# Chosen experts: one-pass float32r products of split operands in place of FP32 matmuls

## The chip, the cores and the metric

One Trainium2 chip (trn2), of which the program uses one core. The metric is the device time of one execution in microseconds (us). The engines are named as in the profile: PE is TensorE (its weight loads stand apart as PEld), DVE is VectorE, ACT is ScalarE, POOL is GpSimd, SP is SyncE, which here only issues transfers. An engine's name with a q behind it is its sequencer.

## What is computed

The reference is two transformer layers, each of attention and a mixture of experts, on 4096 tokens of 256 features in FP32. The change touches only the last stage but one, the chosen experts of the second layer. Each of 16 experts has picked 512 tokens (its capacity) with a weight for each; for every expert

```
x  = x3[chosen rows]                    # 512 x 256, gathered
h  = gelu(x @ WgT) * (x @ WuT)          # 512 x 1024
y  = (h @ WdT) * weight                 # 512 x 256
acc[chosen rows] += y                   # scattered and added
```

All of it is FP32. A norm over the rows follows and ends the program.

## The kernel before

The program is written by hand, engine by engine, with semaphores; stages follow one another, and `chosen_experts` (from L3402) is the last but one. Its constants: 16 experts (NE), inner width 1024 (FE) in FT = 8 tiles of 128, capacity 512 (CAP) in CT = 4 tiles of 128 tokens, 256 features in KD = 2 halves of 128.

The loop takes two experts in each pass (j = 0 and 1), with a set of weight, input and output buffers for each; the buffers of expert 0's weights are loaded by the stage before (`hold_for_experts` L3082, `load_first_expert` L3089). A list `jobs` (L3426 to L3430) sets the order for all engines: for expert j the tiles f = 1 to 6, each a "g" (gate) and a "u" (up) job; then the "turn" jobs, which transpose the input of the other expert; then tile 7 of expert j, then tile 0 of the other expert; then the "d" (down) jobs, one for each 128 tokens. So the product of tile 7 is taken from PSUM while PE already works on tile 0 of the next expert, and the down product finds its input ready. FIRST names the jobs that are done ahead of the loop.

PE (L3508): g and u are two FP32 matmuls each over 512 tokens, the weights stationary (L3532); d is eight FP32 matmuls over 256 features, 128 tokens of h stationary (L3529); a turn is four transposes (L3526). PSUM has eight banks: two for g, two for u, two for d, two for the turns. A job waits for whoever emptied its bank last.

ACT (L3561) takes the gelu of g from PSUM (L3574) and copies a turned input to SBUF (L3568). DVE (L3594) multiplies gelu and u into h (L3603) and scales the down product by the weights into y (L3608). POOL (L3471) gathers the input of the next expert by index, four indirect transfers of 128 rows (L3485), waiting for the turn that freed the buffer, and scatters y with an add (L3492), one transfer for each 128 tokens; one queue holds both, a scatter of one expert ahead of the gather of the next but one. SP (L3452) loads the weights, 1 MB each for gate, up and down, as soon as PE has used the last tile of the ones before.

The steps of an engine are counted by one semaphore each (`Steps`, L35): mm for PE, act for ACT, dve for DVE. A wait inside the loop is against a count that depends on the pass.

Of the kernel before, what the change touches and what calls it, by code (L numbers as in the profile page):

```python
# [4 lines left out]
F32 = mybir.dt.float32  # L5
BF16 = mybir.dt.bfloat16
# [3075 lines left out]
def hold_for_experts(nc, ctx, scr):  # L3082

    sb = lambda n, shape, dt=F32: ctx.enter_context(nc.sbuf_tensor(n, shape, dt))
    scr["chosen"], scr["chosen_w"] = sb("chosen_rows", [P, NE, CT], I32), sb("chosen_weights", [P, NE, CT])
    scr["first"] = [sb("first_wg", [P, KD, FE]), sb("first_wu", [P, KD, FE]), sb("first_wd", [P, FE // P, D])]


def load_first_expert(sp, io, scr, sem):  # L3089
    for to, name in zip(scr["first"], ("x_WgT", "x_WuT", "x_WdT")):  # L3090
        sp.dma_start(to[:], rows(io[name][0])).then_inc(sem, 16)
# [310 lines left out]
def chosen_experts(nc, io, scr):  # L3402
# [4 lines left out]
    FT = FE // P  # L3407
    with ExitStack() as ctx:
        st = Stage(nc, ctx, "expert", scr)
        first = scr["first"]  # L3410
        wg, wu, wd = [first[0], st.sb("wg1", [P, KD, FE])], [first[1], st.sb("wu1", [P, KD, FE])], [first[2], st.sb("wd1", [P, FT, D])]
# [3 lines left out]
        xg = [st.sb(f"xg{j}", [P, CT, D]) for j in range(2)]  # L3415
        xT = [st.sb(f"xT{j}", [P, KD, CAP]) for j in range(2)]
        gel = [st.sb(f"gelu{f}", [P, CAP]) for f in range(2)]
        h = [st.sb(f"h{j}", [P, FT, CAP]) for j in range(2)]
        y = [st.sb(f"y{j}", [P, CT, D]) for j in range(2)]
        bank = [st.ps(f"bank{i}", [P, CAP]) for i in range(8)]  # L3420
        BANK = {"g": lambda f: f % 2, "u": lambda f: 2 + f % 2, "d": lambda t: 4 + t % 2, "turn": lambda m: 6 + m}
        bank_of = lambda job: BANK[job[1]](job[2])
        turns = lambda j: [(j, "turn", m) for m in range(KD)]
        start_of = lambda j: [(j, "g", 0), (j, "u", 0)]
        FIRST = turns(0) + start_of(0)
        jobs = []  # L3426
        for j in range(2):
            jobs += [(j, k, f) for f in range(1, FT - 1) for k in ("g", "u")]
            jobs += turns(1 - j) + [(j, "g", FT - 1), (j, "u", FT - 1)] + start_of(1 - j)
            jobs += [(j, "d", a) for a in range(CT)]  # L3430
        LAST_D = [x for x in jobs if x[0] == 1 and x[1] == "d"]
        lag = lambda x: int(x in FIRST)
        spot = lambda steps: steps.names.index(next(x for x in FIRST if x in steps.names))
        mm = st.steps("mm", jobs)
# [419 lines left out]
```

## Time and profile before

| | |
|---|---|
| time, median of 3 runs | 3829.77 us (3819.88 to 3830.26) |
| span of the profiled execution, first to last instruction | 3822.2 us |
| total time of the profiled execution | not given beside its span |
| PE busy over the span | 3455.0 us (90%) |
| DVE, ACT, POOL busy | 2243.5 (59%), 1519.7 (40%), 1546.8 (40%) |
| stage of the chosen experts | from about 3100 to 3784 us |

The page of a profile gives the busy time of each engine, the span in 40 equal slices with the busy share in tenths, transfers, the chain of waits, and the costliest groups of instructions by line. A busy PE is not PE at its peak: the records of matmuls overlap, since each is shown with its way through the array, so the pace of a stream is read from the starts and not from the durations. An FP32 matmul stands as two records.

### The profile page before, as it was taken

Reading aid. Unit: us, or ns where it says so; the run is one execution under the profiler, and the core shown is the slowest. Engines: PE = TensorE matmul, PEld = TensorE weight load, DVE = VectorE, ACT = ScalarE, POOL = GpSimd, SP = SyncE. Lnnn points to the kernel's source line nnn. Section 1 sums busy time; section 2 is a strip of 40 time slices with the busy share of each in tenths; the row PEclk is TensorE's granted clock in tenths of the full one; section 3 lists DMA queues with packets and bytes.
Section 4 is the critical chain, followed back from the end, with each engine's and each line's share of the span. In section 5 each row is a group of like instructions: output and inputs, shape, how many; then the busy total and the mean of one; then the engine's idle time right before and its main releaser. Section 6 shows DMA issues by size and latency. Waiting matters only on the chain. (4 is left out here: it accounts for less than half of the span.)

```text
span 3822.2 us, 55181 instructions
## 1 busy us (share of the span) xinstructions
PE 3455.0 (90%) x19410; PEld 1676.5 (44%) x19490; DVE 2243.5 (59%) x3821; ACT 1519.7 (40%) x2300; POOL 1546.8 (40%) x1396
## 2 busy tenths in 40 slices
PE   8989999998999999999789677687889989999995
PEld 3322222222333343333545465444654655566553
DVE  3679999995666336664732479877867521111112
ACT  2357777775444324444223347112652211111112
POOL 3232222223887407887246331244642222222221
PEclk9989999999999999999889866898999999999998
DMA  8833222321111260120522422454541123333333
GB/s 212 226 106 77 64 65 70 80 60 48 44 45 63 82 220 23 45 88 24 184 74 86 145 93 78 160 121 122 171 156 33 34 86 103 92 110 96 102 88 99
DMA packets 314137, 370.57 MB, mean 97 GB/s; under 512 B 56434, under 2 KB 244868, under 8 KB 312900
## 3 DMA queue, kind: packets, MB, share of 16 engines
q1 hardware_dynamic: 268436, 304.79, 25.4%
q0 software_dynamic: 34592, 54.08, 6.9%
q10 hardware_dynamic: 10896, 8.92, 0.8%
q8 instruction: 126, 2.06, 0.2%
q14 instruction: 87, 0.71, 0.1%
HBM read 227.76 MB, written 127.27 MB: 93 GB/s over the span
## 5 line engine op out<-in xcount | busy, mean ns | idle before, releaser
L718 DVE TENSOR_REDUCE heads_mx<-modulated_ring 128x1 f32<-128x512 f32 x976 | 628.1, 684 | 34.8 <-PE modulated_ring L635 28.9
L708 ACT ACTIVATE modulated_probs<-modulated_scores 128x1024 f32<-128x1024 f32 x512 | 496.1, 1021 | 141.9 <-PE modulated_scores L656 141.8
L3603 DVE TENSOR_TENSOR expert_h<-expert_gelu,expert_bank 128x512 f32<-128x512 f32 x128 | 88.0, 688 | 390.1 <-PE expert_bank L3532 381.8
L3574 ACT ACTIVATE expert_gelu<-expert_bank 128x512 f32<-128x512 f32 x128 | 76.4, 597 | 548.3 <-PE expert_bank L3532 545.4
L3492 POOL DMA_INDIRECT scratch_acc<-expert_y,expert_idx x64 | 100.7, 1573 | 428.2 <-DVE expert_y L3608 404.4
L1180 POOL TENSOR_TENSOR causal_total<-causal_total,causal_probs 128x1024 f32<-128x1024 f32 x96 | 227.2, 2366 | 59.2 <-ACT causal_probs L1087 51.8
L1180 POOL TENSOR_TENSOR meta_total<-meta_total,meta_probs 128x1024 f32<-128x1024 f32 x96 | 227.2, 2366 | 58.8 <-ACT meta_probs L1087 51.4
L1109 DVE TENSOR_REDUCE meta_mx<-meta_maxima 128x2 f32<-128x1024 f32 x120 | 146.9, 1224 | 117.7 <-PE meta_maxima L974 117.1
L1109 DVE TENSOR_REDUCE causal_mx<-causal_maxima 128x2 f32<-128x1024 f32 x120 | 146.9, 1224 | 117.4 <-PE causal_maxima L974 116.9
L1087 ACT ACTIVATE causal_probs<-causal_scores 128x1024 f32<-128x1024 f32 x128 | 131.1, 1024 | 143.8 <-PE causal_scores L1000 140.9
L1087 ACT ACTIVATE meta_probs<-meta_scores 128x1024 f32<-128x1024 f32 x128 | 131.0, 1024 | 142.2 <-PE meta_scores L1000 139.2
L665 PE MATMUL modulated_acc<-modulated_probs,modulated_v 128*32 128x512 f32 x1280 | 170.5, 605 | 0.0
L656 PE MATMUL modulated_scores<-modulated_q,modulated_k 128*128 128x512 bf16 x590 | 158.4, 382 | 4.8 <-issue 3.2
L1670 PE MATMUL top_ups<-top_wgu,top_xT 128*128 x284 | 140.2, 616 | 1.9 <-ACT top_xT L1718 1.9
L3608 DVE TENSOR_SCALAR expert_y<-expert_bank,chosen_weights 128x256 f32<-128x256 f32 x64 | 31.0, 484 | 188.5 <-PE expert_bank L3529 188.5
L635 PE MATMUL modulated_ring<-modulated_k,modulated_q 64*128 64x512 bf16 x640 | 126.4, 389 | 9.0 <-DMA modulated_v<-scratch_v 5.8
L1127 DVE RECIPROCAL last_pair_inv<-last_pair_sums 128x128 f32<-128x128 f32 x120 | 111.6, 939 | 32.5 <-ACT last_pair_sums L1058 32.5
L635 PEld LDWEIGHTS modulated_ring<-modulated_k,modulated_q 64*128 64x128 bf16 x640 | 31.0, 92 | 213.6 <-DVE heads_mx L718 186.3
L3532 PE MATMUL expert_bank<-expert_xT,first_wg 128*128 128x512 f32 x256 | 122.3, 600 | 2.6 <-DVEq L64 1.6
L3532 PE MATMUL expert_bank<-expert_xT,expert_wg 128*128 128x512 f32 x256 | 120.4, 592 | 1.0 <-DVE expert_h L3603 1.0
L3532 PE MATMUL expert_bank<-expert_xT,first_wu 128*128 128x512 f32 x256 | 120.4, 592 | 0.0
L3532 PE MATMUL expert_bank<-expert_xT,expert_wu 128*128 128x512 f32 x256 | 120.3, 592 | 0.0
(576 smaller groups left out, 7386.6 us busy)
## 6 DMA issues: line engine op xcount, KB each, us to landing
scratch_v<-proj_v SPq DMA_DIRECT2D x8, 1024.0 KB, 6.6
ahead_ctx<-scratch_ctx SPq DMA_DIRECT2D x16, 512.0 KB, 5.8
scratch_M<-steps_snap SPq DMA_DIRECT2D x16, 512.0 KB, 3.2
chunk_raw_v<-scratch_v SPq DMA_DIRECT2D x64, 128.0 KB, 2.8
chunk_mem<-scratch_M SPq DMA_DIRECT2D x32, 256.0 KB, 2.9
first_wg<-x_WgT SPq DMA_DIRECT2D x8, 1024.0 KB, 4.9
first_wu<-x_WuT SPq DMA_DIRECT2D x8, 1024.0 KB, 7.0
first_wd<-x_WdT SPq DMA_DIRECT2D x8, 1024.0 KB, 6.8
```

Source lines behind the costliest of these rows:

```text
L635: nc.tensor.matmul(ring[bank_of["max", 4 * m + j]][:], qs[s][first(j), place(j), t * P:(t + 1) * P], ks[s][first(j), place(j), keys * CH:( ...
L656: last = nc.tensor.matmul(sc[i][:, x, :], ks[s][:, o, t * P:(t + 1) * P], qs[s][:, o, half * CH:(half + 1) * CH], start=True, stop=True)
L665: last = nc.tensor.matmul(acc[32 * j:32 * j + 32, :], vs[g % SLOTS][:, t, j, :], probs[u % NPROBS][j // 2][:, j % 2, :], start=(t == 0), s ...
L708: nc.scalar.activation(probs[u % NPROBS][i][:], sc[i][:], ACT.Exp, scale=SCALE).then_inc(s_exp, 1)
L718: V.tensor_reduce(mx[h % 2][:, x // 2, 1 - j % 2, j // 2, x % 2:x % 2 + 1], ring[bank_of["max", 4 * m + j]][:], AX.X, ALU.max).then_inc(s_ ...
L1087: nc.scalar.activation(probs[u % NPROBS][:], sc[u % 2][:], ACT.Exp, scale=SCALE).then_inc(s_exp, 1)
L1109: V.tensor_reduce(mx[g % 2][:, x // 2, :, x % 2], maxima_at(m)[:], AX.X, ALU.max).then_inc(s_red, 1)
L1127: V.reciprocal(inv[:, cols], sums[:, cols]).then_inc(s_inv, 1)
L1180: G.tensor_tensor(total[g % 2][:], total[g % 2][:], probs[u % NPROBS][:], ALU.add).then_inc(s_add, 1)
L1670: last = nc.tensor.matmul(ups[i % 2][:], xT[i % 2][:, kd, :], wgu[:, kd, bass.ds(e, 1), :].rearrange("p e n -> p (e n)"), start=(kd == 0), ...
L3492: added[j].done(G.indirect_dma_start(out=scr["acc"], out_offset=bass.IndirectOffsetOnAxis(ap=idx[j][a][:], axis=0), in_=y[j][:, a, :], in_ ...
L3532: last = nc.tensor.matmul(out[:], (wg if kind == "g" else wu)[j][:, kd, m * P:(m + 1) * P], xT[j][:, kd, :], start=(kd == 0), stop=(kd == ...
```

## The change

Each FP32 operand of a matmul is split into a high part, rounded to float32r, and a low part, the rest, also float32r. A product of two operands is then three one-pass float32r matmuls into the same bank: high by high, high by low, low by high. Only the transposes stay FP32.

The splits are made in the loop. A "spot" is a place in the order: a tile (j, f), the turns, or the down product; the order of the spots is that of the jobs before. In the spot of tile n, ACT does the gelu of n, the high part of the weights of tile n + 2 (w: gate and up together, 512 columns, into one of four slots), for tiles 1 to 7 the high part of a piece of the down weights (wd), and the high part of h (h). DVE does the low part of the weights of tile n + 2 (w_low), the product of gelu and u (u, now into a buffer of its own), wd_low and h_low. In the turns ACT makes the high part of the turned input and DVE the low part from PSUM (x_low). Gate and up weights now lie in one buffer wgu. PE waits for the low parts, SP's loads wait for DVE's last w_low and wd_low instead of PE. The down weights have one split buffer for both experts.

```diff
+F32R = mybir.dt.float32r
...
+    WSLOTS, AHEAD = 4, 2
...
+        w_high, w_low = ([st.sb(f"{n}{k}", [P, 2, KD, P], F32R) for k in range(WSLOTS)] for n in ("w_high", "w_low"))
+        wd_high, wd_low = (st.sb(n, [P, FT, D], F32R) for n in ("wd_high", "wd_low"))
...
+        x_high, x_low = (two(n, [P, KD, CAP], F32R) for n in ("x_high", "x_low"))
+        gel, product = two("gelu", [P, CAP]), two("product", [P, CAP])
+        h_high, h_low = (two(n, [P, FT, CAP], F32R) for n in ("h_high", "h_low"))
...
+        for j in range(2):
+            spots += [(j, f) for f in range(1, FT - 1)] + [("turns", 1 - j), (j, FT - 1), (1 - j, 0), ("down", j)]
...
+            if spot[0] == "turns":
+                x = [(spot[1], m) for m in range(KD)]
+                pe_names += [("turn", *n) for n in x]
+                act_names += [("turn", *n) for n in x]
+                dve_names += [("x_low", *n) for n in x]
+            elif spot[0] == "down":
+                pe_names += [("d", spot[1], a) for a in range(CT)]
+                dve_names += [("y", spot[1], a) for a in range(CT)]
+            else:
+                pe_names += [("g", *spot), ("u", *spot)]
+                act_names += [("g", *spot), ahead_of(spot)] + [("wd", *spot)] * (spot[1] > 0) + [("h", *spot)]
+                dve_names += [("w_low", *after(*spot, AHEAD)), ("u", *spot)] + [("wd_low", *spot)] * (spot[1] > 0) + [("h_low", *spot)]
...
-                mm.wait(sp, i, (j, "u", FT - 1), back=1)
...
+                dve_s.wait(sp, i, ("w_low", j, FT - 1), back=1)
...
-                mm.wait(sp, i, (j, "d", CT - 1), back=1)
+                dve_s.wait(sp, i, ("wd_low", j, FT - 1), back=1)
...
+                if kind == "g":
+                    wait_for(pe, dve_s, i, ("w_low", j, m), name)
+                    if m == 0:
+                        wait_for(pe, dve_s, i, ("x_low", j, KD - 1), name)
+                    if not leading:
+                        wait_for(pe, act_s, i, ("g", *after(j, m, -2)), name)
+                if kind == "u" and not leading:
+                    wait_for(pe, dve_s, i, ("u", *after(j, m, -2)), name)
+                if kind in ("g", "u"):
+                    of, k = int(kind == "u"), number(j, m) % WSLOTS
+                    for kd in range(KD):
+                        products = ((w_high[k], x_high[j]), (w_high[k], x_low[j]), (w_low[k], x_high[j]))
+                        for n, (w, x) in enumerate(products):
+                            last = nc.tensor.matmul(bank[2 * of + m % 2][:], w[:, of, kd, :], x[:, kd, :], start=(kd == 0 and n == 0), stop=(kd == KD - 1 and n == 2))
+                if kind == "d":
+                    if m == 0:
+                        wait_for(pe, dve_s, i, ("h_low", j, FT - 1), name)
...
+                        products = ((h_high[j], wd_high), (h_high[j], wd_low), (h_low[j], wd_high))
+                        for n, (h, w) in enumerate(products):
+                            last = nc.tensor.matmul(bank[4 + m % 2][:, 0:D], h[:, f, toks], w[:, f, :], start=(f == 0 and n == 0), stop=(f == FT - 1 and n == 2))
...
+                if kind == "w":
...
+                    ins = copy(w_high[number(j, m) % WSLOTS][:], of_tile(wgu[j], m))
...
+                if kind == "h":
+                    wait_for(act, dve_s, i, ("u", j, m), name)
...
+                    ins = copy(h_high[j][:, m, :], product[m % 2][:])
...
+            rest = lambda out, whole, high: nc.vector.tensor_tensor(out, whole, high.bitcast(F32), ALU.subtract)
...
+                if kind == "w_low":
+                    k = number(j, m) % WSLOTS
+                    wait_for(dve, act_s, i, ("w", j, m), name)
+                    ins = rest(w_low[k][:], of_tile(wgu[j], m), w_high[k][:])
```

## Rows read from the trace of the kernel before

**Rows 1.** The page: busy tenths of PE in 40 equal slices of the span.

```profile
PE   8989999998999999999789677687889989999995
```

**Rows 2.** Busy time in one expert: stretch, us, engines (instructions), granted clock, DMA share, GB/s.

```profile
3341.76:3383.91 42.15, 42.15 (x137) 25.14 (x136) 7.44 (x12) 5.86 (x10) 10.75 (x12) 1.00 0.36 100
```

**Rows 3.** PE's instructions in order of time, one expert: start, us, engine, line, tiles.

```profile
3341.76 1.04 PE L3526 MATMUL expert_bank<-expert_ident,expert_xg 128*128 128x128 f32 x8
3342.63 1.88 PE L3532 MATMUL expert_bank<-expert_xT,expert_wg 128*128 128x512 f32 x4
3344.35 1.88 PE L3532 MATMUL expert_bank<-expert_xT,expert_wu 128*128 128x512 f32 x4
...
3349.50 13.98 PE L3529 MATMUL expert_bank<-expert_wd,expert_h 128*128 128x256 f32 x64
3363.31 1.88 PE L3532 MATMUL expert_bank<-expert_xT,first_wg 128*128 128x512 f32 x4
```

**Rows 4.** PE in order of time, first attention: four one-pass bf16 matmuls, merged.

```profile
238.62 1.03 PE L656 MATMUL modulated_scores<-heads_q,heads_k 128*128 128x512 bf16 x4
```

**Rows 5.** Weight loads in order of time, with matmuls of 8 columns, and with transposes beside.

```profile
1827.17 0.19 PEld L1436 LDWEIGHTS close_bank_out<-close_wr,close_newT 128*128 128x128 f32 x1 [0.24 <-issue]
1827.60 1.75 PEld L1436 LDWEIGHTS close_bank_out<-close_wr,close_newT 128*128 128x128 f32 x15 [0.24 <-issue]
...
3341.76 0.80 PEld L3526 LDWEIGHTS expert_bank<-expert_ident,expert_xg 128*128 128x128 f32 x7 [0.29 <-issue]
```

**Rows 6.** ACT's instructions in order of time, same expert as rows 3.

```profile
3342.47 1.09 ACT L3568 ACTIVATE expert_xT<-expert_bank 128x512 f32<-128x512 f32 x2 [1.56 <-PE expert_bank L3526]
3344.63 0.60 ACT L3574 ACTIVATE expert_gelu<-expert_bank 128x512 f32<-128x512 f32 x1 [1.07 <-PE expert_bank L3532]
```

**Rows 7.** ACT and DVE in order of time in the first projections, where values are split.

```profile
121.67 0.63 ACT L381 ACTIVATE proj_k_part<-proj_k_full 128x512 bf16<-128x512 f32 x1
122.21 0.35 ACT L356 ACTIVATE proj_gate<-proj_bank,proj_modb 128x128 f32<-128x128 f32 x1
122.33 0.69 DVE L430 TENSOR_TENSOR proj_k_rest<-proj_k_full,proj_k_part 128x512 f32<-128x512 f32 x1 [0.20 <-ACT proj_k_part L381]
122.94 0.79 DVE L435 CAST proj_k_part<-proj_k_rest 128x512 bf16<-128x512 f32 x2
```

**Rows 8.** The page, costliest groups by line: busy us, mean ns | idle before, releaser.

```profile
L3603 DVE TENSOR_TENSOR expert_h<-expert_gelu,expert_bank 128x512 f32<-128x512 f32 x128 | 88.0, 688 | 390.1 <-PE expert_bank L3532 381.8
...
L656 PE MATMUL modulated_scores<-modulated_q,modulated_k 128*128 128x512 bf16 x590 | 158.4, 382 | 4.8 <-issue 3.2
```

**Rows 9.** Busy time and granted clock of stretches that begin with a stop of PE.

```profile
46.90:54.30 7.40, 5.04 (x28) 2.40 (x28) 3.85 (x8) 3.05 (x5) 3.61 (x7) 1.00 0.87 251
...
2864.70:2872.10 7.40, 5.01 (x16) 2.40 (x16) 4.85 (x11) 2.15 (x3) 1.99 (x2) 0.77 0.00 0
...
2982.60:2990.40 7.80, 5.01 (x29) 4.27 (x29) 4.98 (x7) 0.77 (x2) 0.00 (x0) 0.81 0.00 0
...
3108.70:3115.30 6.60, 5.03 (x13) 2.39 (x13) 1.37 (x2) 0.60 (x1) 0.00 (x0) 1.00 0.77 266
```

**Rows 10.** PE's first instruction after those stops, idle time before it in brackets.

```profile
49.31 0.64 PE L336 MATMUL proj_bank<-proj_xT,proj_wg 128*32 128x128 f32 x16 [2.35 <-DMA proj_xT<-hT]
...
2867.12 0.38 PE L3237 MATMUL choose_cnt<-choose_reach,choose_ones 128*128 128x128 bf16 x4 [2.39 <-DVE choose_reach L3334]
...
2985.41 1.20 PE L3299 MATMUL choose_pre<-choose_values,choose_hot 128*128 128x20 bf16 x16 [2.79 <-DVE choose_hot L3393]
...
3110.28 1.98 PE L3532 MATMUL expert_bank<-expert_xT,first_wg 128*128 128x512 f32 x4 [1.57 <-DVEq L64]
```

**Rows 11.** One line's instructions: duration ns min/median/max, first and last start.

```profile
L3529 PE MATMUL expert_bank<-first_wd,expert_h x512: 379/379/379, 3138.7 to 3742.5; 128*128 128x256 f32 x171
```

**Rows 12.** POOL in order of time after the down product of rows 3.

```profile
3371.02 0.54 POOL L3482 COPY expert_idx<-chosen_rows 128x1 int32 x4 [4.58 <-PE expert_bank L3532]
...
3376.18 0.95 POOL L3485 DMA_INDIRECT expert_xg<-scratch_x,expert_idx  x1 [0.30 <-issue]
```

More of the change, by code:

```diff
@@ L3432, in chosen_experts @@
-        lag = lambda x: int(x in FIRST)
-        spot = lambda steps: steps.names.index(next(x for x in FIRST if x in steps.names))
-        mm = st.steps("mm", jobs)
-        act_s = st.steps("act", [x for x in jobs if x[1] in ("g", "turn")])
-        dve_s = st.steps("dve", [x for x in jobs if x[1] in ("u", "d")])
-        taken = lambda job: act_s if job[1] in ("g", "turn") else dve_s
+        xg = two("xg", [P, CT, D])
+        x_high, x_low = (two(n, [P, KD, CAP], F32R) for n in ("x_high", "x_low"))
@@ new lines, in chosen_experts, with spot_of @@
+        wd_rows = {f: slice(f if f > 1 else 0, f + 1) for f in range(1, FT)}
+        ahead_of = lambda spot: ("w", *after(*spot, AHEAD))
+        def spot_of(name):
+            kind, j, m = name
+            if kind in ("w", "w_low"):
+                return spots.index(after(j, m, -AHEAD))
+            if kind in ("turn", "x_low"):
+                return spots.index(("turns", j))
+            if kind in ("d", "y"):
+                return spots.index(("down", j))
+            return spots.index((j, m))
@@ L3438, in chosen_experts @@
+        mm, act_s, dve_s = st.steps("mm", pe_names), st.steps("act", act_names), st.steps("dve", dve_names)
+        FIRST = {(x, 0, m) for x in ("turn", "x_low") for m in range(KD)} | {(x, 0, f) for x in ("w", "w_low") for f in range(AHEAD + 1)}
+        FIRST |= {(x, 0, 0) for x in ("g", "u", "h", "h_low")}
+        of_next = lambda name: int(name in FIRST)
         loaded = [st.moves(f"loaded{j}", 3) for j in range(2)]
@@ L3509, in _, with work @@
             pe.wait_ge(s_made, 2)
-            def work(i, job, e, ahead):
-                j, kind, m = job
-                out = bank[bank_of(job)]
-                if (kind, m) == ("turn", 0):
-                    gathered[j].wait(pe, e)
-                if (kind, m) == ("g", 0):
-                    act_s.wait(pe, i, (j, "turn", KD - 1))
-                    loaded[j].wait(pe, e)
-                if (kind, m) == ("d", 0):
-                    dve_s.wait(pe, i, (j, "u", FT - 1))
-                if not ahead:
-                    before, back = user_before(jobs, bank_of, jobs.index(job))
-                    taken(before).wait(pe, i, before, back)
+            def work(i, name, leading):
+                kind, j, m = name
@@ L3550, in _ @@
[L3550 to L3558 removed]
+                        last = nc.tensor.transpose(bank[6 + m][:, a * P:(a + 1) * P], xg[j][:, a, m * P:(m + 1) * P], ident[:])
@@ L3560, in _, with work @@
+                mm.done(last, name)
+            lead(pe, mm, work)
+            with pe.Fori(0, I_ - 1) as i:
+                for name in pe_names:
+                    work(i, name, False)
+            finish(pe, mm, work)
+        of_tile = lambda a, m: a[:, :, :, m * P:(m + 1) * P]
         @block.scalar
         def _(act):
-            def work(i, job, ahead):
-                j, kind, m = job
+            copy = lambda out, src: nc.scalar.activation(out, src, ACT.Copy)
+            def work(i, name, leading):
+                kind, j, m = name
```

203 lines of the change are left out of this document (99 added, 104 removed).

## The prediction

> **What bounds the kernel now.** I read the 40 slices first: TensorE (PE) is at nine tenths in nearly all of the last quarter [rows 1], part of which is the stage that the change rewrites (from about 3100 us on). Then the busy time over one expert: of 42.15 us PE is busy 42.15 at full clock, VectorE (DVE) 7.44 and ScalarE (ACT) 5.86 [rows 2]. The stage is PE, and nothing else. Then the order of PE's work in that expert: one gate or up tile is 4 records in 1.72 us (the start of one to the start of the next), so a tile pair takes 3.44; the eight transposes 0.87; the down product 13.8 for 64 records [rows 3]. Eight pairs, the transposes and the down product are 27.5 + 0.9 + 13.8 = 42.2, the whole period.
>
> A record of 512 columns thus starts every 0.430 us, one of 256 every 0.216. One-pass bf16 matmuls of 512 columns last 0.38 each [rows 8] and four of them 1.03, so one starts every (1.03 - 0.38)/3 = 0.217 [rows 4]. So each FP32 record is two passes, and an FP32 product, which is two records, is four.
>
> **What the change takes from PE.** Three one-pass products replace four passes. No row shows a float32r matmul. Low end: one pass, 0.216 for 512 columns [rows 4]. High end: the two passes of an FP32 record, 0.430 and 0.216 [rows 3]. I take the low end: the passes of FP32 data stream four-byte columns at exactly the bf16 rate, so the width costs nothing. For the down product of 256 columns a pass is 0.108, and there the weight load could decide. Loads of 128 FP32 columns that have almost nothing to hide behind come every (1.75 - 0.19)/14 = 0.111, and with one pass of 128 columns beside each no slower, seven in 0.80 with the last one's own length [rows 5]; so a load runs beside a matmul and costs 0.111 alone. I take 0.111 there.
>
> Per expert: a spot (gate and up of one tile, now 12 matmuls) 12 x 0.216 = 2.59 instead of 3.44; the down product 96 x 0.111 = 10.7 instead of 13.8; transposes unchanged. PE alone would need 8 x 2.59 + 0.9 + 10.7 = 32.3 us instead of 42.15.
>
> The Trainium skill (FP8 and Floating Point Precision, TensorE Precision Notes) says that true FP32 takes four passes and that a reduced FP32 mode reads four bytes and truncates; no run here shows the second yet. The Trainium skill (TensorE: Matmul & The Clock Gate, Back-to-back issue gap) puts a sustained stream at about 131 ns for 512 columns; the trace disagrees, its bf16 stream takes 0.217 [rows 4]. By the page a spot would be an estimated 1.57 us, PE would wait longer for the same splits, and the time would come out about 16 us lower than my sum; I go by the row.
>
> **What it adds, and where that lies.** Per spot, ACT gets two copies of 512 (w, h) and half of one (wd) beside the gelu; DVE gets two subtractions of 512 (w_low, h_low) and half of one beside the product. Prices: gelu 0.60, and 0.49 from one ACT instruction's start to the next (two in 1.09) [rows 6]; an ACT split copy 0.63, next start 0.54; a DVE subtraction 0.69, next start 0.61; a hand-over between the two 0.03 (copy ends 122.30, subtraction starts 122.33) [rows 7]; the product u 0.69 [rows 8]. Half a copy is an estimated 0.3. ACT is then busy about 1.9 of a spot, DVE about 2.1. By busy time alone both would hide under 2.59. They don't, because of the order in which each queue holds them.
>
> ACT runs gelu(n), w(n+2), wd(n), h(n); DVE runs w_low(n+2), u(n), wd_low(n), h_low(n). DVE's u(n) stands behind w_low(n+2), which waits for ACT's w(n+2), which stands behind gelu(n); ACT's h(n) waits for u(n); and gelu(n+1) stands behind h(n). That is a ring, once per spot [rows 6 to 8]: gelu to w 0.49, w 0.63 and hand-over 0.03, w_low to u 0.61, u 0.69 and hand-over 0.03, h to the next gelu 0.54, together **3.02 us**. PE's 2.59 is shorter. wd, wd_low and h_low fit into the ring's gaps and cost nothing: ACT has 0.8 us between w and h free for 0.3 of wd, and h_low ends 0.4 before the next w_low is due. If that cover goes, wd's 0.3 comes on top of each of seven spots.
>
> Now one expert, from PE's start of spot 1 (time 0) after a down product, when the splits are caught up. The first gelu starts at 1.57 (six matmuls, the last one's 0.38 instead of 0.216 [rows 8], and 0.12 to ACT, as from 3342.63 + 1.88 to 3344.63 [rows 3, 6]). Then the ring: gelu(6) at 1.57 + 5 x 3.02 = 16.7. PE needs w_low(n) for spot n and the banks of spot n-2; both come in time (w_low(6) at 12.5, PE's spot 6 at 12.95). PE ends spot 6 at 15.5, the transposes at 16.4 and spot 7 at 19.0. ACT does h(6) at 19.15, then two copies of the turned input, and gelu(7) at 20.7; DVE does h_low(6), two x_low, the second until 21.8. PE's spot 0 of the next expert needs that x_low, so **PE stands from 19.0 to 21.8**. Spot 7's splits (w_low, u, h, h_low: 3.8 after gelu(7)) end at 24.6, and the down product needs them. At full clock PE would end spot 0 at 24.4.
>
> What does a stop of 2.8 us do to the clock? After stops of 2.39 and 2.79 the granted clock of the next stretch is 0.77 and 0.81, between 2.4 and 1.2 GHz; after 1.57 it stays at 1.00, and once after 2.35 too [rows 9, 10]. 0.23 of 7.4 us is 1.7 us of work lost. I take the loss, as the nearest rows do, and 0 as the other end. Then spot 0 ends at 21.8 + 2.6 + 1.7 = 26.1, the down product at 36.8.
>
> **Sum.** 42.15 - 36.8 = 5.35 us per expert. 15 such periods: 80. The last down product: 3.1. The first expert: it starts 0.4 later (x_low behind the copies) and its first spot is shorter at half clock, its down product at about 3134.2 instead of 3138.7 [rows 11]: 4.5. The last expert has no turn and no spot 0, so no stop: 1. Together **89 us**.
>
> **Costed at nothing.** The gather of the next input: GpSimd (POOL) starts its copies 7.7 us after the down product, held by the scatters, and ends the last gather at 13.8 [rows 3, 12]; with an estimated 2 us to land that is 15.7, and PE now wants it at 15.5 instead of 20.6. The turned input isn't used by ACT before 19.7, so about 2.7 us of cover is left; more lag than that counts fully. The weight loads on the SP queue now wait for DVE's last w_low and wd_low instead of PE, nothing but loads is queued behind them there, and they have some 30 us until the next use; the 16 DMA engines are at 0.36 [rows 2]. POOL's scatters still wait for the same y, and DVE's y stand behind spot 0's splits, which end within the down product's first tile or soon after.
>
> The profile's span is 3822.2 us; the profiled execution's own total is not given, but the span lies 7.6 under the median of 3829.8, between the two ends of the runs. Taken off the median: 3829.8 - 89 = **3741**.
>
> **Rivals.**
> The clock holds (chance 0.18): the same ring, no loss, the down product starts at 24.6, the period is 35.3, 23 us less: 3718. For it: the one stop of 2.35 that cost nothing. Against: the other two.
> PE alone (0.10): the ring is under 2.59, because ACT or DVE run closer together than these rows. Period 32.3, saved 158: 3672. Against: each step of the ring has its row.
> A longer ring (0.12): the waits inside the loop add, say, 0.3 to 0.4 us per spot. Each 0.1 costs about 0.6 to 0.7 per expert: 6 steps of 0.35 are 2.1, so 34 us more: 3775. With a ring of about 3.9 the stage would be where it was.
> Slower, weight loads that do not hide (0.08): if a float32r load doesn't run beside the matmul before it, each of the 192 products of an expert takes its 0.111 on top; 8 x 12 x 0.327 + 0.9 + 96 x 0.219 = 53.3, so 11.1 x 16 = 178 more: 4008. It decides from (42.15 - 32.3)/192 = 0.05 us of exposed load. Against: the FP32 loads hide [rows 5].
> The change does not do what it says (0.04): a float32r product takes the two passes of a record. 96 x 0.430 + 0.9 + 96 x 0.216 = 62.9 per expert, 332 more: 4162.
>
> **How the numbers follow.** The forecast (ring bound, clock lost) has 0.48. Its own spread, 0.1 on the ring and 0 to 1.7 on the clock, is 3715 to 3765. PE alone below and the longer ring above are taken into the range: 3668 to 3785; the two slow cases and what is left, together under 0.2, stay out. About 0.3%, 11 us, can be told from no change here. Faster 0.86, same 0.03, slower 0.11.
>
> **What would show it.** Right: in the middle experts PE has one stop of some 2 to 4 us per expert just ahead of a gate tile, released by DVE's x_low, none of note elsewhere but ahead of the down product; ACT's gelus stand 3.0 apart, not 2.6; DVE's u starts one subtraction after w_low and not at PE's end; the granted clock dips after the stop; the period is about 36.8 and the down product about 10.7. Wrong: PE without stops (PE alone); one-pass matmuls farther apart than 0.22, or weight loads with idle PE beside them (the slow rivals); PE stopped ahead of the transposes by the gather's DMA (its cover was too small); the down product far from 10.7 (the load's price).

## The result, and the profile after

The kernel after the change takes 3732.08 us (median; 3730.27 to 3737.97) against 3826.93 (3819.88 to 3830.26) before: ratio 0.9753, 95% interval 0.974 to 0.9766, so 94.9 us less where 89 were forecast. The span of the profiled execution goes from 3822.2 to 3729.7 us, 92.5 less; the times from the trace below are of these two executions.

Busy time of the kernel after in three stretches, in the columns of [rows 2]: one expert from its spot 1 to the next expert's, the stretch with the stop, the down product.

```profile
3330.15:3366.33 36.18, 34.54 (x202) 30.21 (x201) 21.61 (x37) 16.53 (x33) 11.40 (x13) 1.00 0.42 116
3349.90:3356.90 7.00, 5.36 (x32) 4.37 (x31) 5.51 (x10) 4.54 (x9) 0.00 (x0) 1.00 0.67 249
3354.79:3366.33 11.54, 11.54 (x97) 11.54 (x97) 3.44 (x6) 0.71 (x2) 4.50 (x3) 1.00 0.46 112
```

An expert is 36.18 us instead of 42.15 [rows 2]; from the down product at 3138.04 to the one at 3643.69 are 14 periods of 36.12 on average. DVE has gone from 7.44 to 21.61 us busy and ACT from 5.86 to 16.53. PE stands idle for 36.18 - 34.54 = 1.64 us of an expert. The granted clock is 1.00 in all three rows, that of the stop included.

PE in order of time, the same expert: answers to [rows 3].

```profile
3346.51 1.04 PE L3574 MATMUL expert_bank<-expert_ident,expert_xg 128*128 128x128 f32 x8
...
3349.92 0.39 PE L3588 MATMUL expert_bank<-expert_x_high,expert_w_low 128*128 128x512 f32 x1
3351.94 0.49 PE L3588 MATMUL expert_bank<-expert_x_high,expert_w_high 128*128 128x512 f32 x1 [1.64 <-ACT expert_w_high L3613]
...
3354.79 0.31 PE L3600 MATMUL expert_bank<-expert_wd_high,expert_h_high 128*128 128x256 f32 x1
3354.93 0.28 PE L3600 MATMUL expert_bank<-expert_wd_low,expert_h_high 128*128 128x256 f32 x1
3355.05 0.28 PE L3600 MATMUL expert_bank<-expert_wd_high,expert_h_low 128*128 128x256 f32 x1
```

A float32r product is one record, not two: 96 for the gate and up tiles of an expert, 96 for its down product. One of 512 columns starts every 0.227 us (six spots from 3330.15 to the transposes at 3346.51 are 72 of them in 16.36), one of 256 every 0.120 (3354.93 to 3355.05, and 96 of them in 11.54). A spot is 2.73 us, the down product 11.54. The one stop stands ahead of spot 0 of the next expert.

ACT and DVE in order of time: one turn of the ring in the middle of the expert, and what precedes the stop.

```profile
3334.83 0.58 ACT L3632 ACTIVATE expert_gelu<-expert_bank 128x512 f32<-128x512 f32 x1
...
3335.31 0.62 ACT L3613 ACTIVATE expert_w_high<-first_wgu 128x512 fp32r<-128x512 f32 x1
...
3335.96 0.69 DVE L3652 TENSOR_TENSOR expert_w_low<-first_wgu,expert_w_high 128x512 fp32r<-128x512 f32 x1 [0.32 <-ACT expert_w_high L3613]
3336.57 0.68 DVE L3668 TENSOR_TENSOR expert_product<-expert_gelu,expert_bank 128x512 f32<-128x512 f32 x1
...
3337.29 0.63 ACT L3613 ACTIVATE expert_h_high<-expert_product 128x512 fp32r<-128x512 f32 x1 [1.05 <-DVE expert_product L3668]
3337.83 0.58 ACT L3632 ACTIVATE expert_gelu<-expert_bank 128x512 f32<-128x512 f32 x1
...
3349.80 1.07 ACT L3613 ACTIVATE expert_x_high<-expert_bank 128x512 fp32r<-128x512 f32 x2
...
3350.53 1.28 DVE L3652 TENSOR_TENSOR expert_x_low<-expert_bank,expert_x_high 128x512 fp32r<-128x512 f32 x2
...
3353.89 0.69 DVE L3652 TENSOR_TENSOR expert_h_low<-expert_product,expert_h_high 128x512 fp32r<-128x512 f32 x1 [0.36 <-ACT expert_h_high L3613]
```

The gelus are 3.00 apart. Between them lie, in order, w_high at 0.48, w_low at 1.13, the product at 1.74, h_high at 2.46: the ring, hop by hop. The second x_low ends at 3351.81, and PE starts spot 0 at 3351.94. The bracket of that matmul names an ACT split of that moment, but for spot 0 the program has PE wait for the low weights of its own tile, for x_low and for the gelu of tile 6 only, and of these x_low comes last, 0.13 ahead of PE. In two of the runs below the bracket names x_low itself, and PE starts the same 0.13 behind it.

What PE waited for from 3110 to 3690 us, in total, times, longest:

```profile
PE expert_bank L3588 <- ACT expert_w_high L3613: 22.6, 14, 1.6
...
PE expert_bank L3588 <- DVE expert_x_low L3652: 1.5, 1, 1.5
```

Fourteen stops of 1.6 us at most and one of 1.5, one ahead of each spot 0, and little else: the three entries left out are single stops in the first and the last expert, 3.7 us together. The longest of them, 2.33 ahead of the last down product, comes back below.

### The profile page after: what moved, and what is told of

It is laid out like the page before. It is cut to its first block and busy times, and to the rows that moved or that the text cites. A ratio compares the mean times of both kernels' runs of the same rounds, so it can differ in the third digit from the quotient of the medians.

```text
span 3729.7 us, 58940 instructions
## 1 busy us (share of the span) xinstructions
PE 3346.2 (90%) x20514; PEld 1760.2 (47%) x20514; DVE 2468.7 (66%) x4221; ACT 1691.2 (45%) x2668; POOL 1557.3 (42%) x1396
## 5 line engine op out<-in xcount | busy, mean ns | idle before, releaser
L719 DVE TENSOR_REDUCE heads_mx<-modulated_ring 128x1 f32<-128x512 f32 x976 | 627.9, 683 | 36.8 <-PE modulated_ring L636 30.8
L3588 PE MATMUL expert_bank<-expert_x_high,expert_w_high 128*128 128x512 f32 x512 | 203.5, 398 | 27.0 <-ACT expert_w_high L3613 22.6
L3588 PE MATMUL expert_bank<-expert_x_high,expert_w_low 128*128 128x512 f32 x512 | 200.3, 391 | 0.0
L3588 PE MATMUL expert_bank<-expert_x_low,expert_w_high 128*128 128x512 f32 x512 | 200.2, 391 | 0.0
L657 PE MATMUL modulated_scores<-modulated_q,modulated_k 128*128 128x512 bf16 x640 | 166.1, 382 | 0.0
L3600 PE MATMUL expert_bank<-expert_wd_high,expert_h_high 128*128 128x256 f32 x512 | 145.9, 285 | 2.3 <-DVEq L65 2.3
L3600 PE MATMUL expert_bank<-expert_wd_low,expert_h_high 128*128 128x256 f32 x512 | 145.5, 284 | 0.0
L3600 PE MATMUL expert_bank<-expert_wd_high,expert_h_low 128*128 128x256 f32 x512 | 145.5, 284 | 0.0
L3613 ACT ACTIVATE expert_h_high<-expert_product 128x512 fp32r<-128x512 f32 x128 | 81.0, 633 | 135.2 <-DVE expert_product L3668 135.2
```

What stands on the lines that cost most here:

```text
L657: last = nc.tensor.matmul(sc[i][:, x, :], ks[s][:, o, t * P:(t + 1) * P], qs[s][:, o, half * CH:(half + 1) * CH], start=True, stop=True)
L719: V.tensor_reduce(mx[h % 2][:, x // 2, 1 - j % 2, j // 2, x % 2:x % 2 + 1], ring[bank_of["max", 4 * m + j]][:], AX.X, ALU.max).then_inc(s_ ...
L3588: last = nc.tensor.matmul(bank[2 * of + m % 2][:], w[:, of, kd, :], x[:, kd, :], start=(kd == 0 and n == 0), stop=(kd == KD - 1 and n == 2))
L3600: last = nc.tensor.matmul(bank[4 + m % 2][:, 0:D], h[:, f, toks], w[:, f, :], start=(f == 0 and n == 0), stop=(f == FT - 1 and n == 2))
```

## The experiments

The theory at this point: the period is the ring (w_low ahead of u on DVE) plus the stop that it makes ahead of spot 0; PE's one-pass matmuls cost 0.010 to 0.012 us more than the bf16 pace, which shortened the stop and so kept the clock. The rivals: it is the sum of DVE's and ACT's work and not its order; the passes are dear for another reason (the weight loads); the gather or the transfers set the end.

### The ring: order against amount

```diff
-                dve_names += [("w_low", *after(*spot, AHEAD)), ("u", *spot)] + ...
+                dve_names += [("u", *spot), ("w_low", *after(*spot, AHEAD))] + ...
```

DVE takes the product ahead of the low part of the weights. Not one instruction is added or left out.

> DVE's list has the product u(n) ahead of w_low(n+2) in each spot; nothing else is changed. Ring theory (u behind w_low, h behind u, the next gelu behind h make a ring of 3.0 us a spot, x_low comes 21.8 us into the expert, PE stops 1.6 us for it): without w_low the ring is 2.4, shorter than PE's 2.72 a spot, so the gelus stand 2.72 apart, the stop ahead of spot 0 goes (under 0.3 left), and the expert takes PE's own 8 x 2.72 + 0.9 + 11.5 = 34.2 instead of 36.15: 16 x 1.95 = 31 us less than the changed kernel, about 3701. Rival (PE's passes set the period and the stop of 1.6 comes from the transposes, the gather or the load of weights): the stop stays, 3732.

Measured: 3709.89 us (3703.07 to 3713.62), ratio to before 0.9684 (0.9666 to 0.9701). PE and ACT in order of time: the start of spot 0, which had the stop of 1.64 before it, and two gelus.

```profile
3380.46 0.49 PE L3588 MATMUL expert_bank<-expert_x_high,expert_w_high 128*128 128x512 f32 x1 [0.16 <-DVE expert_x_low L3652]
```

```profile
3364.56 0.58 ACT L3632 ACTIVATE expert_gelu<-expert_bank 128x512 f32<-128x512 f32 x1
...
3367.28 0.58 ACT L3632 ACTIVATE expert_gelu<-expert_bank 128x512 f32<-128x512 f32 x1
```

The gelus follow PE, 2.6 to 2.8 apart (2.72 in the rows shown), and the stop is down to 0.2 us at most; the period is 34.66 instead of 36.12. So it is the order. The 9 us over the ring's expectation have two visible parts: the period is 34.66 and not 34.2 (15 times 0.45 is 7), and the stage began 3.6 us later in this execution (first transposes at 3107.64, in the change at 3104.03).

The other way round: one more subtraction of 512 columns into a spare tile on DVE, once ahead of w_low, inside the ring, and once ahead of wd_low, outside it.

```diff
                 if kind == "w_low":
...
+                    rest(spare[:], of_tile(wgu[j], m), w_high[k][:])
                     ins = rest(w_low[k][:], of_tile(wgu[j], m), w_high[k][:])
```

> One more subtraction of 512 (into a tile that nobody reads) on DVE in every spot, ahead of w_low. Ring theory: each step of the ring grows by 0.61, the gelus stand 3.61 apart, x_low comes 6 x 0.61 = 3.7 later, PE stops about 5.3 us for it, and the period is 39.8 at full clock, 41.5 if the clock is lost: time 3790 to 3817. Rival (PE's passes): DVE is busy 21.6 of 36.15 us, the extra 4.9 fit, 3732.

```diff
                 if kind == "wd_low":
                     wait_for(dve, act_s, i, ("wd", j, m), name)
+                    nc.vector.tensor_tensor(spare[m % 2][:], wd[j][:, 0:2, :], wd[j][:, 0:2, :], ALU.subtract)
```

> One more subtraction of 512 of the same price (into tiles that nobody reads) on DVE in the seven spots with wd_low, ahead of wd_low and behind the product u. Ring theory: DVE there waits 0.36 us for ACT's h and 0.31 later for the next w, together 0.67 against 0.61, so the ring stays at 3.0 to 3.05 and the time at 3732 to 3740. Rival (DVE's busy time as such sets the pace): as with the extra one ahead of w_low, some 16 x 3.7 = 59 us more.

Measured: 3809.43 inside, 3739.32 outside (one time each; the change 3730.27 to 3737.97). The same subtraction, 0.69 us long, costs some 77 us in one place, where all eight spots of an expert have it, and some 7 in the other, where seven have it. ACT with the extra inside the ring, two gelus, 3.59 apart, and PE with its stops there:

```profile
3331.76 0.58 ACT L3633 ACTIVATE expert_gelu<-expert_bank 128x512 f32<-128x512 f32 x1
3335.35 0.58 ACT L3633 ACTIVATE expert_gelu<-expert_bank 128x512 f32<-128x512 f32 x1
```

```profile
3330.72 0.49 PE L3589 MATMUL expert_bank<-expert_x_high,expert_w_high 128*128 128x512 f32 x1 [0.57 <-DVE expert_w_low L3653]
3341.10 0.49 PE L3589 MATMUL expert_bank<-expert_x_high,expert_w_high 128*128 128x512 f32 x1 [3.76 <-ACT expert_w_high L3614]
```

The ring grows by the one subtraction, 0.60 from start to start; the stop ahead of spot 0 grows to 3.76, and the ring now also holds PE up by its w_low. Outside the ring the gelus stay 3.00 apart and 12 of 15 periods are 34.3 to 36.6. The other three are 37.5 to 37.9: the stop is 1.79 or 1.80 there, and the clock falls after it; in the other middle experts it is 1.75 to 1.81, and the clock holds. In the first expert, ahead of these periods, a stop of 1.82 cost the clock as well. Busy time and granted clock of one such stretch:

```profile
3354.50:3361.50 7.00, 5.21 (x18) 4.18 (x18) 5.90 (x11) 3.75 (x8) 0.00 (x0) 0.76 0.58 219
```

### What the passes cost, and what the clock does

All split tiles in bfloat16 instead of float32r, so that the low and high parts keep fewer digits; the order of the work stays.

```diff
-        w_high, w_low = ([st.sb(f"{n}{k}", [P, 2, KD, P], F32R) for k in range(WSLOTS)] ...
+        w_high, w_low = ([st.sb(f"{n}{k}", [P, 2, KD, P], BF16) for k in range(WSLOTS)] ...
```

> All split parts are bfloat16 instead of float32r, so a part keeps fewer digits; same instructions, same order. Pace of the passes: if the 0.227 and 0.120 us of the changed kernel (one pass of 512 or 256 columns is 0.213 or 0.107, so 0.013 more for each matmul) belong to the four-byte operands, bf16 takes 0.217 and 0.110 as before, a spot 2.60, the down product 10.6; if they belong to the three-product pattern, they stay. Ring theory: the split instructions cost the same, so x_low still comes at 21.8, and PE's stop grows to about 2.6 us: then either the clock is lost as my prediction had it (1.7 us, period about 36.7, time about 3741) or it holds (period 35.2 to 35.3, time about 3717). Rival (PE's passes alone set the period): 8 x 2.60 + 0.9 + 10.6 = 32.3 plus the stop of 1.6, time about 3695.

Measured: 3722.51 us (3720.65 to 3731.19), ratio 0.973 (0.9713 to 0.9747), between its two main cases, and the trace shows why. PE after the stop of two different experts, one fence each, and the two stretches with the granted clock:

```profile
3348.61 0.39 PE L3588 MATMUL expert_bank<-expert_x_high,expert_w_high 128*128 128x512 bf16 x1 [2.52 <-ACT expert_w_high L3613]
3348.83 0.38 PE L3588 MATMUL expert_bank<-expert_x_low,expert_w_high 128*128 128x512 bf16 x1
```

```profile
3383.47 0.39 PE L3588 MATMUL expert_bank<-expert_x_high,expert_w_high 128*128 128x512 bf16 x1 [2.44 <-ACT expert_w_high L3613]
...
3384.34 0.63 PE L3588 MATMUL expert_bank<-expert_x_low,expert_w_high 128*128 128x512 bf16 x1
3384.76 0.63 PE L3588 MATMUL expert_bank<-expert_x_high,expert_w_low 128*128 128x512 bf16 x1
...
3387.75 0.28 PE L3600 MATMUL expert_bank<-expert_wd_high,expert_h_high 128*128 128x256 bf16 x1
```

```profile
3345.50:3352.50 7.00, 4.48 (x26) 2.21 (x25) 5.88 (x11) 4.54 (x9) 0.00 (x0) 1.00 0.66 261
3380.50:3387.80 7.30, 4.64 (x15) 1.70 (x15) 5.49 (x10) 4.66 (x9) 0.00 (x0) 0.77 0.71 261
```

The bf16 matmuls start every 0.216 to 0.217 us (512 columns) and 0.110 (256), within 0.001 of the figures that the prediction had taken for float32r. With them the stop is 2.4 to 2.5 us, near the forecast 2.8, and the clock loss is there, in 6 of the 14 middle periods: matmuls 0.42 apart, which is 1.2 GHz, until spot 0 is done or nearly so. Those six periods average 36.22 us, the other eight 34.97. Two of the eight (35.18 and 35.30) begin with a down product that was still slow at its start; the remaining six average 34.88, and counted against these one loss is worth some 1.5 us, where the prediction had put 1.7 on every expert. The length of the stop does not decide: of the two shown, the longer (2.52) keeps the clock and the shorter (2.44) loses it.

The Trainium skill (TensorE: Matmul & The Clock Gate, the section "Wait — 56ns, not 53.3ns?") gives the pace of a warm stream as the columns at 2.4 GHz and about 2.5 ns: an estimated 216 and 109 ns. The bf16 rows agree; the float32r rows, 227 and 120, lie 11 ns over both.

Is this surplus the weight load? Loads last 188 to 192 ns with float32r and 98 with bf16. The down product in halves of 128 columns, with all else as in the change, asks what the load alone costs:

```diff
-                    for f in range(FT):
-                        products = ((h_high[j], wd_high), (h_high[j], wd_low), (h_low[j], wd_high))
-                        for n, (h, w) in enumerate(products):
+                    for half, f, n in [(a, b, c) for a in range(2) for b in range(FT) for c in range(3)]:
+                        h, w = ((h_high[j], wd_high), (h_high[j], wd_low), (h_low[j], wd_high))[n]
+                        cols = slice(half * P, (half + 1) * P)
...
```

> The down product alone is done in halves of 128 columns, so that it has 192 matmuls for an expert instead of 96, with the same products. It tells why a one-pass matmul of 256 columns starts every 0.120 us and not every 0.108. Theory A (a weight load paces it, about 0.111 to 0.120 for any matmul this short): 192 x 0.120 = 23.0 us, 11.5 more for each of 16 experts: 3732 + 184 = 3916. Theory B (columns at 0.108 for 256, and about 0.012 for each matmul whatever its size): 192 x (0.054 + 0.012) = 12.7, 1.2 more for an expert: about 3750. Something between the two would be a price of its own for short matmuls.

Measured: 3907.52 us (one time). PE in its down product:

```profile
3369.86 0.27 PE L3600 MATMUL expert_bank<-expert_wd_high,expert_h_high 128*128 128x128 f32 x1
...
3370.86 0.28 PE L3600 MATMUL expert_bank<-expert_wd_high,expert_h_high 128*128 128x128 f32 x1
```

Nine of them in 1.00: one every 0.111 us, the pace of [rows 5], whatever the columns. 192 times 0.111 is 21.3 us instead of 11.5, and the period went from 36.12 to 46.05. So the load's floor is 0.111, as the prediction had it, and theory A holds with 0.111 instead of 0.120. But at 256 columns the change's 0.120 lies above this floor, and at 512 columns the floor is far away: there it is the columns and 10 to 12 ns more for each matmul, which the load's floor doesn't explain. What these are stays open.

One down product of this run is far longer, the last, after a stop of 2.31 us:

```profile
3827.50:3866.20 38.70, 38.67 (x192) 38.68 (x192) 1.45 (x3) 0.00 (x0) 4.64 (x3) 0.53 0.09 11
```

Its matmuls start 0.111 apart for the first 2.5 us and 0.213 from there to the end, at half the clock. So some 16 of the 175 us that this run takes more than the change are this, and the 16 down products themselves are some 9.9 each.

### Less work for PE

The third product (low weights by high input) is left out of the gate and up tiles, so their result is less exact; the splits are still made.

```diff
-                        products = ((w_high[k], x_high[j]), (w_high[k], x_low[j]), (w_low[k], x_high[j]))
+                        products = ((w_high[k], x_high[j]), (w_high[k], x_low[j]))
```

> Leaves out the third product of gate and up (low weights by high input), so a spot is 8 matmuls, 1.82 us; all splits are still made. Ring theory: x_low still comes at about 21.8, so PE's stop grows from 1.6 to about 8 us and the saving of 7 spots is given back; spot 0 ends 21.8 + 1.8 = 23.6 at full clock, h_low of tile 7 at 24.6 then holds the down product; period 36.1, and up to 38 with the clock lost after the long stop: 3731 to 3760. Rival (PE's passes): 8 x 0.91 = 7.3 us an expert less, 3615.

Measured: 3741.69 us (one time), that is some 10 us slower than the change with 32 matmuls less for every expert. PE in order of time, its stops in one expert:

```profile
3338.89 0.49 PE L3588 MATMUL expert_bank<-expert_x_high,expert_w_high 128*128 128x512 f32 x1 [0.55 <-DVE expert_w_low L3652]
...
3344.87 0.49 PE L3588 MATMUL expert_bank<-expert_x_high,expert_w_high 128*128 128x512 f32 x1 [0.87 <-DVE expert_w_low L3652]
3347.53 1.09 PE L3574 MATMUL expert_bank<-expert_ident,expert_xg 128*128 128x128 f32 x8 [0.54 <-DMA expert_xg<-scratch_x,expert_idx]
3354.04 0.79 PE L3588 MATMUL expert_bank<-expert_x_high,expert_w_high 128*128 128x512 f32 x1 [3.58 <-ACT expert_w_high L3613]
```

From the fourth spot on the starts are the ring's 2.99 apart, and PE waits ahead of each of these three gates (0.55, 0.89 and 0.87); ahead of the transposes it waits 0.54 for the gather, and after a stop of 3.58 ahead of spot 0 the clock is down, as the granted clock of that stretch shows:

```profile
3351.00:3358.00 7.00, 3.96 (x10) 3.19 (x11) 5.56 (x10) 4.66 (x9) 0.00 (x0) 0.67 0.69 260
```

The expectation had put the whole loss into one stop of some 8 us; the waits come to 6.4 together, spread over five places. The rest is the prediction's mechanism, and the time lies in the range expected: a shorter pass turned into longer waiting, and the longest stop into a slower clock.

### The gather's cover

The prediction had counted 2.7 us of cover for the gather of the next input. One kernel keeps the change's gate and up part and does the down product as before, in FP32 and without its splits:

```diff
-                act_names += [("g", *spot), ahead_of(spot)] + [("wd", *spot)] * (spot[1] > 0) + [("h", *spot)]
+                act_names += [("g", *spot), ahead_of(spot)]
...
-                dve_s.wait(sp, i, ("wd_low", j, FT - 1), back=1)
+                mm.wait(sp, i, ("d", j, CT - 1), back=1)
...
+                        last = nc.tensor.matmul(bank[4 + m % 2][:, 0:D], h[j][:, f, toks], wd[j][:, f, :], start=(f == 0), stop=(f == FT - 1))
```

> Gate and up as in the changed kernel, the down product as before: FP32, 64 records, no wd, wd_low, h and h_low; DVE writes the product straight into h. Ring theory: gelu(n+1) no longer stands behind h(n), so there is no ring, PE never stops, and the expert takes 8 x 2.72 + 0.9 + 13.8 = 36.5, against 36.15 with all splits: 3732 + 16 x 0.35 = 3738, so the split of the down product brings almost nothing as long as the ring stands. Rival (each part saves its own passes): the down product's saving of 13.8 - 11.5 = 2.3 us an expert is lost, 3732 + 37 = 3769.

Measured: 3755.72 us (3740.37 to 3764.43), ratio 0.981 (0.9777 to 0.9842). In most experts PE is busy throughout: without the ring it is bound by itself, at 36.5 us. But in four PE stops ahead of the transposes, for 3.45 to 3.70 us, and the period is 41.6 to 42.0; four times some 5.3 are 21 us, so that without these stops an estimated 3734 would be left, near the expected 3738. In a fifth, the last, it stops for 0.51. Busy time of an undisturbed expert, then PE in a disturbed one:

```profile
3296.25:3332.73 36.48, 36.48 (x171) 31.00 (x169) 13.46 (x22) 10.05 (x18) 11.26 (x12) 1.00 0.43 115
```

```profile
3389.62 1.35 PE L3573 MATMUL expert_bank<-expert_ident,expert_xg 128*128 128x128 f32 x8 [3.70 <-DMA expert_xg<-scratch_x,expert_idx]
```

POOL and SP in order of time before that stop, the last piece of the gather and the next transfer of weights:

```profile
3383.50 1.13 POOL L3539 DMA_INDIRECT expert_xg<-scratch_x,expert_idx  x1 [0.30 <-issue]
```

```profile
3384.01 0.38 SPq L3515 DMA_DIRECT2D expert_wgu<-x_WgT  x1
```

The down product had ended at 3369.24, so the last piece went out 14.26 us behind it and 0.5 ahead of 2 MB of weights. In the four experts with a long stop it goes out at 14.24 to 14.26, in the others at 13.0 to 13.4, and there is no stop. The fifth is telling: its piece goes out at 14.18, but no weights follow any more, and the stop is 0.51. So late and ahead of the weights it costs 3.5 us and more; as late without them, by this one case, half a microsecond. In the change it goes out at 10.8 to 11.6 (3377.15 against 3366.33 here) and no stop of this kind occurs. What makes it earlier there? One difference is the load of the down weights, which the change issues before the down product instead of behind it. Only that load put back:

```diff
                 dve_s.wait(sp, i, ("wd_low", j, FT - 1), back=1)
+                mm.wait(sp, i, ("d", j, CT - 1), back=1)
```

> The full change, but the load of the next down weights waits for the end of PE's down product again, as in the kernel before; in the change it goes about 12 us earlier. Theory (that transfer shares the DMA engines with POOL's scatters, holds them, and with them the copies and the gather of the next input): POOL's copies start about 7.9 us after the end of the down product instead of 5.6, the last gather is issued at about 14.6 instead of 12.2, where the gate and up weights of the next expert start to load, and PE stops for the gather ahead of the transposes in some experts, by up to 3.7 us: 3735 to 3765. Rival (what was seen with the down product left in FP32 has to do with its other order of work, not with this load): copies at 5.6 as in the change, no stop ahead of the transposes, 3732.

Measured: 3731.96 us (one time). POOL in order of time, the first of the copies ahead of the gather and the last piece, of the change, and then of this kernel, whose down product ended at 3366.73:

```profile
3371.97 1.07 POOL L3537 COPY expert_idx<-chosen_rows 128x1 int32 x4 [2.51 <-PE expert_bank L3588]
...
3377.15 1.40 POOL L3540 DMA_INDIRECT expert_xg<-scratch_x,expert_idx  x1 [0.30 <-issue]
```

```profile
3373.99 0.54 POOL L3538 COPY expert_idx<-chosen_rows 128x1 int32 x4 [4.12 <-PE expert_bank L3589]
...
3379.26 0.95 POOL L3541 DMA_INDIRECT expert_xg<-scratch_x,expert_idx  x1 [0.30 <-issue]
```

Half of the theory holds: the copies come 7.1 to 8.2 us behind the down product instead of 5.6 to 6.1, the last piece 12.5 to 13.6. But no stop of note follows (in the expert with 13.6 PE is idle for 0.04 us), and the time is the change's: the cover was larger than the 1.0 to 2.7 us that this load takes of it. The change's early load is a gain that nothing needed; the last 0.6 us and more that tipped the FP32 kernel come from elsewhere, and what it is was not tried by itself.

### The version that beats both

bf16 parts and the product ahead of w_low, the first two edits together; again with fewer digits in the parts than the change keeps.

> Bfloat16 parts and the product u(n) ahead of w_low(n+2) on DVE, both edits together. If the pace belongs to the four-byte operands and the ring to the order, both gains stand: PE alone, 8 x 2.60 + 0.9 + 10.7 + 0.4 that were left over with u first = 32.8 an expert, 3710 - 16 x 1.85 = 3680, less if the splits are still in time for the faster PE. If DVE (busy 21.6 of each expert) or ACT no longer keep up with spots of 2.60, stops come back ahead of spot 0 or of the gates, and it gets no lower than 3700.

Measured: 3674.72 us (3672.74 to 3680.43), ratio 0.9605 (0.9588 to 0.9622). One expert's busy time:

```profile
3331.68:3364.24 32.56, 32.09 (x199) 19.62 (x201) 20.97 (x37) 16.61 (x34) 10.95 (x12) 1.00 0.46 129
```

The period is 32.55 in 13 of the 14 middle periods and 32.34 in the last, the stop ahead of spot 0 is 0.3 us, and the clock holds there. With the ring out of the way bf16 parts bring 35 us (3674.72 against 3709.89); with the ring in place they had brought 10 (3722.51 against 3732.08), and the stops took the rest. Of the parts in float32r, the version with u first (3709.89) is the best.

## Why the prediction was right, and where it was not

PE in order of time at the ends of the stage, of the kernel before and then of the change:

```profile
3100.12 1.97 PE L3526 MATMUL expert_bank<-expert_ident,expert_xg 128*128 128x128 f32 x8 [13.47 <-DMA expert_xg<-scratch_x,expert_idx]
...
3728.90 13.98 PE L3529 MATMUL expert_bank<-first_wd,expert_h 128*128 128x256 f32 x64
...
3769.35 14.05 PE L3529 MATMUL expert_bank<-expert_wd,expert_h 128*128 128x256 f32 x64 [1.17 <-DVEq L64]
```

```profile
3104.03 1.97 PE L3574 MATMUL expert_bank<-expert_ident,expert_xg 128*128 128x128 f32 x8 [14.72 <-DMA expert_xg<-scratch_x,expert_idx]
```

The last down product of the change, and the granted clock of its first 4 us:

```profile
3677.52 0.39 PE L3600 MATMUL expert_bank<-expert_wd_high,expert_h_high 128*128 128x256 f32 x1 [2.33 <-DVEq L65]
```

```profile
3677.50:3681.50 4.00, 3.98 (x20) 3.98 (x21) 0.00 (x0) 0.00 (x0) 0.00 (x0) 0.57 0.02 4
```

With these, the end of that product at 3690.78, the down products of the change at 3138.04 and 3643.69, and the one before at 3138.7 [rows 11], the sum term by term between the two profiled executions:

| term | forecast | measured |
|---|---|---|
| 14 middle periods | 14 x 5.35 = 74.9 | 14 x (42.15 - 36.12) = 84.4 |
| last expert | 5.35 + 1 = 6.4 | 40.45 - 33.83 = 6.6 |
| last down product, first start to last end | 3.1 | 14.05 - 13.26 = 0.8 |
| first expert, transposes to down product | 4.5 | 38.60 - 34.01 = 4.6 |
| start of the stage | not in it | 3100.12 to 3104.03: -3.9 |
| from its end to the end of the program | not in it | 38.8 to 39.0: -0.2 |
| sum | 89 | 92.3 (spans: 92.5) |

The sign and the size came out, and the time lies in the range. Two errors in opposite directions stand behind the middle periods, and that they nearly cancel is luck.

**The price of a one-pass matmul failed.** The prediction took the low end, "the passes of FP32 data stream four-byte columns at exactly the bf16 rate, so the width costs nothing". They cost 0.227 and 0.120 instead of 0.216 and 0.111: a spot 2.73 instead of 2.59, the down product 11.54 instead of 10.7. With bf16 parts the figures taken are the ones measured, so the error is in the data type alone. Passes farther apart than 0.22 are one of the prediction's own signs of being wrong. For the down product it had reasoned that the load decides; the load's floor is 0.111 as it said, but the float32r matmul is above it.

**The stop and the clock failed with it.** PE comes to spot 0 later (3349.92 + 0.23 = 3350.15, that is 20.0 instead of 19.0), while x_low lets it go when it was forecast (21.8). The stop is then 1.64 (1.8 counted from the pace, as the forecast was) and not 2.8, and the clock stays at 1.00 in all middle experts, as after the nearest stop among the rows, 1.57 and no loss [rows 10]. So the stop of 2 to 4 us and the dip of the clock, which were to show it right, are both missing there. "I take the loss, as the nearest rows do" rested on a stop that wasn't there. The period is 0.8 (down product) + 0.25 (spot 0) longer and 1.7 (clock) shorter than forecast, 0.65 less together: 36.12 instead of 36.8. The rival in which the clock holds had that step right, but at 35.3 a period it carries the same mispriced passes. And where the passes cost what the prediction took, with bf16 parts, the loss came in 6 of 14 periods only, and the time was 3722.51: dearer passes and a clock that held happened to add up to nearly the forecast.

**The last expert does stop.** "The last expert has no turn and no spot 0, so no stop", said the prediction, but the ring holds up the h_low of tile 7 there too: PE stands for 2.33 ahead of the last down product, until that h_low has ended (3677.46). There the clock does fall, to 0.57 over the first 4 us, and the product takes 13.26 us from first start to last end, where the others take 11.7. The loss of 1.6 is near the forecast 1.7, in a place where none was forecast; with the dearer passes it is why the last down product saved 0.8 and not 3.1.

**The ring held**, to 0.02 us: 3.00 for a forecast 3.02, each hop within 0.02 of its row; only the first gelu came 0.1 later, at 1.67. That DVE's and ACT's order, and not their busy time, is what PE waits for is shown from three sides: the order turned round takes 22 us off, an instruction more inside it adds 77, the same one outside adds 7. That wd, wd_low and h_low cost nothing held too, as did that w_low comes in time in the middle of an expert. The down product, for which a wait of note was allowed, hardly waits: its h_low ends at 3354.58, and PE is busy until 3354.79.

**What was costed at nothing** stayed at nothing: no stop for the gather, whose cover was more than the 2.7 us counted, since its last piece is issued 10.8 to 11.6 us behind the down product instead of 12.9 (3376.18 [rows 12] against 3363.31 [rows 3]). The early load of the down weights accounts for that by the run that put it back (12.5 to 13.6); the prediction had looked at that load for its own lateness alone, and not at what it would stop holding up. The slow rivals are out: loads run beside the matmuls (PEld 30.21 of 36.18 us in an expert without a stop for it), and a product is one record.

**Outside the sum.** The stage began 3.9 us later, of which 1.25 is a longer wait for the first gather (14.72 instead of 13.47). In the experiments' executions the same point lies anywhere from 3098.05 to 3107.64, so no row ties it to the change.

## What to carry to other kernels

When work is handed to two in-order engines, write out for each the chain from one iteration's instruction to the same one of the next, hop by hop from start to start: here it gave the bound to 0.02 us where busy shares (DVE 60%, ACT 46%) pointed at PE, and moving one instruction past another was worth 22 us; a data type with cheaper passes was worth 10 without that move and 35 with it. Price the new form of an instruction from both ends all the way through: 5 to 9% on a matmul decided whether a stop was 1.6 or 2.5 us, and with that whether the clock could fall. A pass that gets shorter behind a ring is paid back as a stop, and can cost more than it saved (two products instead of three: 10 us slower).

## What was not expected of the hardware

A one-pass float32r matmul took 10 to 12 ns more, start to start, than the pace of bf16 ones of the same shape, at 256 columns as at 512, while at 128 columns the weight load set 0.111 us. After stops of PE ahead of spot 0 the clock was lost in none of 15 at 1.5 to 1.6 us (the change), in 4 of 15 at 1.7 to 1.8 (the extra outside the ring), in 7 of 15 at 2.4 to 2.5 (bf16, with the matmuls 0.42 apart until spot 0 was done or nearly so), and in all 15 at 3.7 to 3.8 (the extra inside the ring). A longer stop lost it more often, but the length alone did not decide. Once lost in the last down product, it was back after 4 us with matmuls of 256 columns (3677.5 to 3681.5, the change), while with matmuls of 128 columns it stayed down for the 36 us that were left (0.213 apart to the end). And a gather's last piece issued 0.5 us ahead of the next weights' transfer, in the kernel with the FP32 down product, cost PE 3.45 to 3.70 us; issued 1.4 us ahead (3497.65 against 3499.09) or more, it cost none.
